# Moving the block of chosen tokens out of its own stage and into the batch slots of the second expert layer

**Profiler page.** The page is one execution under the profiler, slowest core; times in us unless marked ns, Lnnn a source line. Parts: engine busy times, 40 slices in busy tenths (PEclk is TensorE's granted clock), DMA queues, the critical chain, the costliest instruction groups (busy, mean ns, idle before and its releaser), DMA issues. The chain is left out here.

```text
span 3072.1 us, 34910 instructions
## 1 busy us (share of the span) xinstructions
PE 2769.8 (90%) x12680; PEld 1446.8 (47%) x12680; DVE 1329.7 (43%) x3091; ACT 1003.9 (33%) x2322; POOL 791.9 (26%) x900
## 2 busy tenths in 40 slices
PE   4899998789999889999999999899998898999757
PEld 2455655433343244444544544455655566444344
DVE  5564564345556431030130120455564575455443
ACT  2566675134434201011010011265566353111100
POOL 1555463146666600000000000365563100000000
PEclk8999999779999889999999999899999899999856
DMA  4000000000000050000000010232332002100000
GB/s 137 1 1 1 1 1 1 18 1 1 1 1 1 1 206 0 0 1 0 0 0 0 0 37 0 83 119 88 105 115 64 1 1 69 59 14 14 14 1 28
DMA packets 79826, 91.22 MB, mean 30 GB/s; under 512 B 12408, under 2 KB 63425, under 8 KB 79530
## 3 DMA queue, kind: packets, MB, share of 16 engines
q1 hardware_dynamic: 79658, 88.99, 8.9%
HBM read 86.82 MB, written 2.14 MB: 29 GB/s over the span
## 5 line engine op out<-in xcount | busy, mean ns | idle before, releaser
L1844 PE MATMUL PS<-eb_g,ff_h 128*128 128x512 f32 x1024 | 440.1, 592 | 0.0
L1844 PEld LDWEIGHTS PS<-eb_g,ff_h 128*128 128x128 f32 x1024 | 194.6, 190 | 244.9 <-issue 244.9
L880 POOL TENSOR_TENSOR cb_sc<-cb_toep,cb_mk 128x128 f32<-128x128 f32 (+3 forms) x256 | 216.0, 872 | 201.9 <-ACT cb_pr L916 197.2
L880 POOL TENSOR_TENSOR cb_bias<-cb_bias,cb_mk 128x128 f32<-128x128 f32 (+3 forms) x256 | 214.0, 866 | 163.5 <-DMA cb_bias<-in_fside_16xSxS 163.4
L853 POOL MEMSET cb_rd<- 128x512 f32 x2 | 1.0, 524 | 938.5 <-POOLq L2322 878.1
L498 PE MATMUL PS<-ident,cb_pr 128*128 128x128 f32 x1280 | 197.1, 285 | 30.4 <-ACT cb_pr L916 28.8
L487 PE MATMUL PS<-cb_kT,cb_QT 64*128 64x128 f32 (+3 forms) x1024 | 209.3, 486 | 3.6 <-DVE cb_nm L705 2.7
L1385 DVE TENSOR_REDUCE gb_bmax<-PS 128x16 f32<-128x1024 f32 x128 | 156.4, 1223 | 122.6 <-PE PS L1195 121.4
L498 PEld LDWEIGHTS PS<-ident,cb_pr 128*128 128x128 f32 x1280 | 137.1, 142 | 123.0 <-issue 112.8
L705 DVE CUSTOM_DVE_ANT_0 cb_sc<-PS,cb_sc,cb_sneg 128x128 f32<-128x128 f32 (+3 forms) x256 | 129.9, 547 | 138.3 <-PE PS L487 137.5
L1195 PE MATMUL PS<-gb_ks,gb_qs 32*128 32x512 f32 x512 | 153.0, 677 | 37.3 <-DVE gb_bmax L1385 32.2
(11 more groups left out here) (488 smaller groups left out, 4565.3 us busy)
## 6 DMA issues: line engine op xcount, KB each, us to landing
cb_bias<-in_fside_16xSxS SPq DMA_DIRECT2D x64, 256.0 KB, 2.8
cb_bias<-in_fside_16xSxS SPq DMA_DIRECT2D x64, 192.0 KB, 2.4
ff_h<-in_L_ffn_h_w SPq DMA_DIRECT2D x2, 4096.0 KB, 22.6
cb_bias<-in_fside_16xSxS SPq DMA_DIRECT2D x64, 128.0 KB, 2.1
cb_toep<-rel_table SPq DMA_DIRECT2D x1, 4096.0 KB, 15.7
cb_bias<-in_fside_16xSxS SPq DMA_DIRECT2D x64, 64.0 KB, 2.2
eb_M<-in_L_ffn_attention_mask SPq DMA_DIRECT2D x4, 1024.0 KB, 5.6
ff_w<-in_L_ffn_w_w SPq DMA_DIRECT2D x3, 1024.0 KB, 7.9
```

Of the source, the lines that this page charges most:

```text
L880: ins = pool.tensor_tensor(biases(v, e), turned(h, n) if L0 else biases(v, e), mk[:, b % 2, packed(t):packed(t) + n], ALU.add)
L1844: ins = pe.matmul(PS[:, bank, :], wf[f"h{step}"][:, k, m * P:m * P + P], src[:, k, :], start=(k == 0), stop=(k == FC - 1))
```

**Old kernel.**

| what | value |
|---|---|
| median of 3 runs | 3073.43 us (3067.94 to 3073.45) |
| profiled execution | 3073.91 us, span 3072.1 us |
| TensorE busy in the span | 2769.8 us (90%) |
| VectorE busy | 1329.7 us (43%) |
| ScalarE busy | 1003.9 us (33%) |
| GpSimd busy | 791.9 us (26%), none after the second layer's attention |
| granted TensorE clock | 0.941 of full over the span |

**Computes.**

```python
# second expert layer, for every token: 8 experts, of which 2 have a weight, and 2 shared ones
gp = leaky(einsum('th,ehm->etm', x, w_gate)); up = einsum('th,ehm->etm', x, w_up)
y_all = einsum('etm,emh->eth', gp * up, w_down)
y = (y_all[topk_idx] * topk_w).sum(1) + leaky(x @ sw_gate) * (x @ sw_up) @ sw_down

# the block on chosen tokens, x here is that y
weights = (x @ router_w)[..., 0] + router_b[0]
topv, topi = top_k(weights, 64)
sel_mask = weights > topv[:, -1]
sel_idx = sort(topi[:, :63])
x_sel, pos_sel, w_sel = x[sel_idx], position_ids[sel_idx], weights[sel_idx]
hn = rmsnorm(x_sel, ln1)
q, k = rope(heads(hn @ wq), pos_sel), rope(heads(hn @ wk), pos_sel)      # 16 heads of 16
a = softmax(q @ k.T / sqrt(16) + mask[sel_idx, sel_idx])
x1 = x_sel + (a @ heads(hn @ wv)) @ wo
x2 = x1 + gelu(rmsnorm(x1, ln2) @ w1) @ w2                               # 1024 hidden
out = zeros.at[sel_idx].set(x2 * w_sel) + x * (1 - sel_mask)
# the layer's input is added to this
```

**Change tried.**

`routed_block` is removed. Its steps become pieces for one batch each, and are put into the slots of the expert layer: in the slots of batch b stand the attention of the chosen tokens of batch b-2 and the feed-forward half and output of batch b-3. The rest (all of batches 2 and 3, the second half of batch 1) stands behind the last slot in a fixed interleaving with the last choice, with a ring of four PSUM banks (`late`) that the slots no longer need. In the slots the small pieces get two banks (7 and 3) in place of one, and the gate products one bank in place of two.

Other parts: the angles and sines of all 2048 positions are computed once, in the first batch's slots, and stand as extra columns of `Y`, so the matmul with `hot` gathers them with the rows. The router weights are multiplied as a 128x128 operand with equal columns (`rrep`), so they come out on all partitions at once and `weights_everywhere` falls away. The third of the three counts over 512 tokens is dropped; a 64th rank gives the threshold instead. The hidden product is computed for 63 columns of one batch at a time (before: 252, all four). The store of `out` goes in halves of a batch. One barrier falls away.

```diff
-        gates, ups, spreads = Ring(sm, "g", (2, 3)), Ring(sm, "u", (4, 5)), Ring(sm, "s", (6,))
-        mixed, ya, yb = Ring(sm, "m", (7,)), Ring(sm, "y", (0,)), Ring(sm, "z", (1,))
+        gates, ups, spreads = Ring(sm, "g", (2, 3) if L0 else (2,)), Ring(sm, "u", (4, 5)), Ring(sm, "s", (6,))
+        mixed, ya, yb = Ring(sm, "m", (7,) if L0 else (7, 3)), Ring(sm, "y", (0,)), Ring(sm, "z", (1,))
+        late = None if L0 else Ring(sm, "l", (2, 4, 5, 6))
...
+                def token_scores(ring, q, pair):
+                    groups = (2 * pair, 2 * pair + 1)
+                    banks = [ring.put(pe, ("S", q, gg)) for gg in groups]
+                    if pair == 0:
+                        at(("qkT", q)).wait_emptied(pe, ("qkT", q))
+                    for ch in range(HC):
+                        for gg, bank in zip(groups, banks):
+                            part = slice(32 * gg, 32 * gg + 32)
+                            ins = pe.matmul(PS[0:R, bank, ch * R:ch * R + R], qkT[part, 0, ch, :], qkT[part, 1, ch, :],
+                                            start=True, stop=True, tile_position=(32 * gg, 0))
...
+                def hidden(ring, q):
+                    bank = ring.put(pe, ("h1", q))
+                    at(("T", q, 1)).wait_emptied(pe, ("T", q, 1))
+                    for m in range(FC):
+                        for c in range(DC):
+                            ins = pe.matmul(PS[:, bank, m * R:m * R + R], wr["w1"][:, c, m * P:m * P + P],
+                                            hnT[:, 1, c * R:c * R + R], start=(c == 0), stop=(c == DC - 1))
...
+                        if b > 1:
+                            if e == 0:
+                                turn_normed(mixed, q, 0)
+                            elif e == 1:
+                                queries_keys(mixed, q)
+                                token_values(mixed, q)
+                            elif e == 3:
+                                token_scores(mixed, q, 0)
+                            elif e == 5:
+                                turn_probabilities(mixed, q)
+                            elif e == 6:
+                                mix_values(mixed, q)
+                            elif e == 7:
+                                turn_mixed(mixed, q)
...
+                        if b > 1:
+                            if e == 2:
+                                turn_queries(mixed, q)
+                            elif e == 3:
+                                token_scores(mixed, q, 1)
+                            elif e == 8:
+                                token_out(mixed, q)
+                            elif e == 9:
+                                turn_normed(mixed, q, 1)
+                        if b > 2:
+                            if e == 4:
+                                hidden(mixed, q - 1)
+                            elif e == 5:
+                                processed(mixed, q - 1)
+                            elif e == 7:
+                                back_to_rows(mixed, q - 1)
                 if not L0:
                     down(B - 1, NX - 2)
                     chosen_mask(B - 2)
                     down(B - 1, NX - 1)
-                    token_weights(B - 1)
-                    rows(B - 1, 0)
-                    weights_everywhere(B - 1)
-                    rows(B - 1, 1)
-                    chosen_rows(B - 1)
-                    mask_columns(B - 1)
-                    turn_choice(B - 1)
-                    chosen_mask(B - 1)
+                    turn_normed(late, 2, 0)
+                    queries_keys(late, 2)
+                    token_weights(3)
+                    token_values(late, 2)
+                    hidden(late, 1)
...
+                    turn_queries(late, 2)
+                    processed(late, 1)
+                    token_scores(late, 2, 0)
+                    token_scores(late, 2, 1)
+                    turn_probabilities(late, 2)
+                    mix_values(late, 2)
+                    turn_mixed(late, 2)
+                    token_out(late, 2)
+                    back_to_rows(late, 1)
+                    chosen_rows(3)
+                    mask_columns(3)
...
+                    hidden(late, 2)
+                    turn_normed(late, 3, 0)
+                    queries_keys(late, 3)
+                    token_values(late, 3)
+                    chosen_mask(3)
+                    processed(late, 2)
+                    turn_queries(late, 3)
...
+                    hidden(late, 3)
+                    processed(late, 3)
+                    back_to_rows(late, 3)
```

More of the change, by code:

```diff
@@ new lines, in queries_keys @@
+                def queries_keys(ring, q):
+                    bank = ring.put(pe, ("qk", q))
+                    at(("T", q, 0)).wait_emptied(pe, ("T", q, 0))
+                    for k, name in enumerate(("wq", "wk")):
+                        for c in range(DC):
+                            ins = pe.matmul(PS[0:R, bank, k * D:k * D + D], hnT[:, 0, c * R:c * R + R], wr[name][:, c, :],
+                                            start=(c == 0), stop=(c == DC - 1))
+                    ins.then_inc(ring.filled(("qk", q)), 1)
@@ new lines, in turn_probabilities, with mix_values @@
+                def turn_probabilities(ring, q):
+                    for half in range(2):
+                        bank = ring.put(pe, ("pT", q, half))
+                        if half == 0:
+                            pe.wait_ge(sm["rb_exp"], q + 1)
+                        for i in range(8):
+                            ins = pe.transpose(PS[0:R, bank, i * R:i * R + R], sT[:, 8 * half + i, :], ident[0:R, 0:R])
+                        ins.then_inc(ring.filled(("pT", q, half)), 1)
+                def mix_values(ring, q):
+                    bank = ring.put(pe, ("av", q))
+                    at(("v", q)).wait_emptied(pe, ("v", q))
+                    if q == 0:
+                        pe.wait_ge(sm["rb_zero"], 1)
+                    for i in range(H):
+                        if i % 8 == 0:
+                            at(("pT", q, i // 8)).wait_emptied(pe, ("pT", q, i // 8))
+                        h = HC * (i % HC) + i // HC
+                        ins = pe.matmul(PS[0:R, bank, h * AV:h * AV + AV], pT[:, i, :], V[:, h, :], start=True, stop=True)
+                    ins.then_inc(ring.filled(("av", q)), 1)
@@ new lines, in turn_mixed, with token_out @@
+                def turn_mixed(ring, q):
+                    bank = ring.put(pe, ("oT", q))
+                    at(("av", q)).wait_emptied(pe, ("av", q))
+                    for c in range(DC):
+                        ins = pe.transpose(PS[:, bank, c * R:c * R + R], o[:, c * P:c * P + P], ident[0:R, 0:R])
+                    ins.then_inc(ring.filled(("oT", q)), 1)
+                def token_out(ring, q):
+                    bank = ring.put(pe, ("wo", q))
+                    at(("oT", q)).wait_emptied(pe, ("oT", q))
+                    for c in range(DC):
+                        ins = pe.matmul(PS[0:R, bank, 0:D], oT[:, c * R:c * R + R], wr["wo"][:, c, :], start=(c == 0),
+                                        stop=(c == DC - 1))
+                    ins.then_inc(ring.filled(("wo", q)), 1)
@@ new lines, in processed, with back_to_rows @@
+                def processed(ring, q):
+                    bank = ring.put(pe, ("h2", q))
+                    at(("h1", q)).wait_emptied(pe, ("h1", q))
+                    for m in range(FC):
+                        ins = pe.matmul(PS[0:R, bank, 0:D], g[:, m * R:m * R + R], wr["w2"][:, m, :], start=(m == 0),
+                                        stop=(m == FC - 1))
+                    ins.then_inc(ring.filled(("h2", q)), 1)
+                def back_to_rows(ring, q):
+                    for half in range(2):
+                        bank = ring.put(pe, ("sc", q, half))
+                        if half == 0:
+                            pe.wait_ge(sm["rb_proc"], q + 1)
+                            mixed.wait_emptied(pe, ("ST", q))
+                        for e in range(2):
+                            t = 2 * half + e
+                            ins = pe.matmul(PS[:, bank, e * D:e * D + D], ST[:, q, t * P:t * P + P], pc[:, :], start=True,
+                                            stop=True)
+                        ins.then_inc(ring.filled(("sc", q, half)), 1)
@@ new lines, in turn_normed @@
+                def turn_normed(q, k):
+                    item = ("T", q, k)
+                    bank = at(item).take(dve, item)
+                    if k == 0:
+                        dve.tensor_tensor(rest[:, q * NT:q * NT + NT], Y[:, q * NT:q * NT + NT, D],
+                                          PS[:, bank, DC * R:DC * R + 1].to_broadcast([P, NT]), ALU.is_le)
+                    for c in range(DC):
+                        ins = dve.tensor_scalar(hnT[:, k, c * R:c * R + R], PS[:, bank, c * R:c * R + R],
```

(143 more changed lines are left out.)

530 lines of the change are left out of this document (221 added, 309 removed).

**After the run.** The kernel now needs 2.2% less time.

The changed kernel takes 3001.66 us (median of 4, 3000.61 to 3006.73), the kernel before 3071.68 us (median of 4, 3067.94 to 3073.45). The ratio is 0.9777, 95% interval 0.976 to 0.9794: 70 us, or 2.2%, faster. The prediction was 3011 us, with a range of 2993 to 3033.

A forecast was written before the change was run, and what follows sets the result against it. The prediction took TensorE to bound the expert slots and mutual waits of the engines to bound the tail. It summed -187 + 93 + 32 = -62 us to 3011 us, with a range of 2993 to 3033.

The forecast's parts named there:

- the tail shrink to 93 us: Behind the last expert slot: last choice and block, 187 us before, would take 93 us, as waits vanish.
- the slots grow by 32: Expert slots: they would end 32 us later, from about 24 us of moved work and some 8 us of stalls.
- too small a term for the work: Expert slots: batch 0 whole 18 us, half of batch 1 9 us, as TensorE time at full clock.
- a term for the banks with the wrong sign: Expert slots: one gate bank in place of two, and longer VectorE and ScalarE queues, would add some 8 us of stalls.
- 90 to 95 us for the tail: Behind the slots: last choice, batch 2 and batch 3, about 38 us plus about 52 us, in place of 187 us.
- 38 us on the time until the rows of batch 3 are gathered: Start of the tail: router weights, counts and batch 2's attention, which stands in front, would take about 38 us.
- 52 us on batch 3's chain: End of the tail: one batch's chain from norm to store, with batch 2's feed-forward inside it, about 52 us.
- 27 us on the pieces of one and a half batches: Expert slots: TensorE work moved in, 18 us for batch 0 and 9 us for half of batch 1.
- 24 us a batch: Block in the tail before the change: TensorE's 94 us for four batches, about 24 us each at the low clock.
- a stage at its limit: Expert slots before the change: TensorE is the limit, busy 257 of 263 us at full clock.
- 3 us for the router weights: Expert slots: 3 us less TensorE work, as the router weights are no longer spread.
- the strongest way to the other side: Slots of batches 2 and 3: in-order queues stall TensorE over 3 us in each of 20, 3080 us; chance of slower 0.03.

**Why the prediction was right, and which of its terms were wrong.**

**Main cause.** Most of the 70 us was idle time of TensorE in the tail, which is all that stands behind the last expert slot. Before the change, the last choice of tokens and the block on the chosen ones took 187.2 us there, of which TensorE was busy 107.2, at a granted clock of 0.65. After it the tail takes 97.6 us, busy 74.6, at 0.74, so 57 us of idle time went. The expert slots, where TensorE is nearly always busy and at full clock, grew by only 22.8 us. The prediction had this mechanism: it let the tail shrink to 93 us and the slots grow by 32, 3011 us in sum against a measured 3001.7.

The closeness of the sum is in part luck. The slots grew by 9.2 us less than forecast and the tail came out 4.6 us longer, and inside the slots too small a term for the work stood beside a term for the banks with the wrong sign.

**Placement.** With the block's pieces for batch 0 and the attention half of batch 1 taken out of the slots and put behind them, all else as changed, the kernel took 3035.75 us, 34 us more than the changed one. The same pieces cost 67.2 us there and 34.6 us in the slots. What falls away in the slots is the waiting of one engine for another, and the low clock that comes with it. The 34 us hold for pieces that stand behind the slots nearly in a row; interleaved with the others they might have cost less there, and no run tried it. Even with them behind the slots the kernel was 36 us faster than before. On the kernel before, the exchange of PSUM banks gave 15 of these and the small parts 7; what is left, an estimate of some 14 us if the parts add up, belongs to the cutting by batch and the interleaving with the last choice.

**The order behind the slots.** The prediction counted 90 to 95 us for the tail, by taking batch 2's work as fitting into the waits of batch 3's choice and block. The tail measured 97.6 us. With the same pieces in a row it took 130.4 us and the kernel 3037.17 us, so the interleaving is worth 35.5 us and is as much a condition of the gain as the placement. The parts don't add up to 70, as each was taken from a different kernel.

**What was mis-sized in the tail: the last batch's chain.** The prediction put 38 us on the time until the rows of batch 3 are gathered; it took 36.9. It put 52 us on batch 3's chain from there to the store; it took 60.7. It gave no working for the 52 us. Four products of that chain (hidden, output of the feed-forward half, probabilities with values, and the attention's output) ran at the lower clock and took 18.9 us, where the same instructions at full clock elsewhere in this kernel took some 10.5, so what the lower clock costs is about the size of the miss. Whether the 52 us had counted on it, the prediction does not tell.

**What was mis-sized: the work of the pieces in the slots.** The prediction put 27 us on the pieces of one and a half batches, at 18 us for a whole one. TensorE's busy time for them was 30.5 us, by the two kernels with and without them in the slots, which is 20.3 us a batch. The estimate came from 24 us a batch, less a discount for the clock, but the products with the key and value weights had run at full clock before (0.9 us each a batch) and took 1.05 us in the slots. The hidden product, which the prediction named without a figure of its own, took 3.7 us a batch for 2.5 us before: it did shrink from the 10.0 us for all four batches, but not to a quarter.

**What had the wrong sign: the banks.** The prediction added 8 us of stalls for one PSUM bank in place of two for the gate products, and for longer queues. With the pieces in the slots TensorE did wait 4.1 us more, nearly all for the normed rows from VectorE. But the gate bank cost nothing. It went to the small pieces (the short groups of matmuls for choice and block that stand between the expert products), which had shared one bank, and this exchange alone, on the kernel before, made it 14.8 us faster (3056.53 us): the slots fell from 269.4 to 261.2 us, with TensorE busy all of that time. The windows of the kernel before had shown 6.2 us of idle TensorE there, and the prediction read that as a stage at its limit. The gate copy takes 0.6 us and the next gate product begins some 4 us later, so one bank was enough for it, whereas two small pieces in a row always met in one bank. The growth of the slots adds up as 30.5 + 4.1 for the pieces, -8.2 for the banks and -3.6 for the small parts, 22.8 us in place of the 32 forecast. The -3.6 us is a difference with the new banks in place; with the old banks the small parts gave the slots nothing (269.8 us for 269.4).

**The small parts.** The prediction priced one of them, 3 us for the router weights that are no longer spread. Router weights on all partitions, sines once, two counts in place of three and the early fills, put on the kernel before without the rest, gave 7 us (3064.39 us), although they took 8.5 us of work off VectorE in the tail and a second product for the router weights off TensorE. TensorE waited 2.9 us for the routing that stands behind the new chain of angles, and the product of the mask with the one-hot matrix took 7.08 us at a clock of 0.50 in place of 3.78 us. Why the clock was low there stays open.

**What the strongest way to the other side would have needed** was TensorE waiting over 3 us more in each of 20 slots, enough to eat the gain (20 times 3 us is 60 us and ends near 3071 us; its 3080 us would need 3.5 us a slot). In the changed kernel it was idle 5.5 us in all slots together. But the risk was real and lay close by: with two banks for the gate products and one for the small pieces, as before, and all else as changed, the kernel took 3050.29 us, which leaves 21 of the 70 us. The slots then took 330.8 us in place of 292.2: 18.4 us more idle time, and 20.2 us more busy time, of which an estimated 17.5 us is the lower clock and 2.7 us score products that no longer alternate between two banks. So the exchange of banks is worth 49 us once the pieces stand in the slots, against 15 us without them.

**What stays open.** Whether the first batches' pieces, interleaved with the rest behind the slots, would have cost less than 67.2 us was not tried. Single profiles put the start of the expert layer between 2585.7 and 2594.5 us with the same code ahead of it. Differences of 3 to 5 us between medians, such as the part of the 14.8 us that doesn't lie in slots or tail, can't be put down to anything.

**To carry to other kernels.**

A serial stage at the end that works on few rows is mostly waits; cut it by batch and put its pieces into the slots of the busy stage ahead, where they cost about half here (34.6 us for 67.2), and interleave what is left. Give the small pieces two PSUM banks before doing so, even at the expense of a wide product's second bank, whenever the wide product's copy is far shorter than the time to its next turn (here 0.6 us against some 4). When TensorE is at 98% in a stage, look at what the last 2% wait for: here it was a ring of one bank, and a second bank made the stage 8 us shorter.

**What the runs showed of the hardware.**

Short waits cost nearly double. In the changed kernel with one PSUM bank for all small pieces no single wait of TensorE in the slots was over 1.94 us, yet the granted clock was 0.91 over the last 90 us of slots, where it is 1.00 with two banks. A gate product of four matmuls took 3.78 us, the lower level of 1.2 GHz, in place of 1.94 us at 2.4 GHz. 18.4 us more of idle time brought an estimated 17.5 us more of busy time by the clock. One such wait alone did not do it: behind a wait of 1.93 us in the changed kernel the next four matmuls took 1.98 us, and behind the same wait of 1.94 us with one bank, where a wait of 1.82 us had stood 15 us ahead of it, 3.59 us. The Trainium skill, "TensorE: Matmul & The Clock Gate", section "A second HAM failure mode: psum-queue depth-cycling", tells of a kernel in which short idle times between groups of matmuls, as they cycle through PSUM banks, make the clock swing between its two levels; this run agrees, with 0.91 and the two durations.

The same is seen in the tail. The chain of batch 3, the last to run with nothing beside it, had its hidden product at 7.06 us, while the same 32 instructions took 3.75 us for batch 2, with other pieces around it. With the pieces of the tail in a row, batch 2's took 7.06 us as well. Timeline of the changed kernel:

```profile
2944.38 3.75 PE L2028 MATMUL PS<-eb_hnT,rw_w 128*128 128x63 f32 x32
...
2977.16 7.06 PE L2028 MATMUL PS<-eb_hnT,rw_w 128*128 128x63 f32 x32 [0.66 <-DVE eb_hnT L2348]
```

Products of 32 rows that alternate between two row groups of the array and two PSUM banks overlap: 64 score products took 2.7 us in the slots that way, and an estimated 5.4 us at the same clock one group after the other (0.67 us for eight).
